# First context block and first Toeplitz half exchange their DMA queues

## The diff under test

The first context block (512 KB) leaves SyncE's queue and is issued by ScalarE after its wait for the first x rows. The first Toeplitz half (1024 KB) takes its place, second on SyncE's queue. No semaphore, buffer or computation changes.

```diff
             sp.dma_start(rows[:, 0:GB, :], x_v[:, 0:GB, :]).then_inc(rows_in, 16)
-            sp.dma_start(win(arena, CTX_AT, [[1, CG]]), ctx_t[0]).then_inc(ctx_in, 16)
+            load_toe(sp, 0)
             sp.dma_start(rows[:, GB:B, :], x_v[:, GB:B, :]).then_inc(others_in, 16)
...
             act.dma_start(gates[:, 1:2], g_ffn.partition_broadcast(P)).then_inc(gates_in, 16)
-            load_toe(act, 0)
             act.wait_ge(rows_in, 16)
+            act.dma_start(win(arena, CTX_AT, [[1, BLK * HD * GB]]), ctx_t[0]).then_inc(ctx_in, 16)
             load_toe(act, 1)
             act.wait_ge(iota_done, 6)
```

## The program it belongs to

```python
# first half: k = v = ctx, q = layernorm(x), 16 heads of 8 rows
kv  = einsum('bhil,bhjl->bijhl', k_, v_)
y   = irfft(rfft(kv, n=2L) * rfft(ssm_kernel, n=2L))[..., :L]
out = y + kv * D[None, None, None, :, None]
out = einsum('bijhl,bhil->bjhl', out, q_)
x = x + tanh(g_xattn[0]) * out
# second half: router, 4 of 8 groups, 6 of 32 experts, and a shared expert
x = x + tanh(g_ffn[0]) * (routed(layernorm(x)) + shared(layernorm(x)))
```

## Baseline

| what | value |
| --- | --- |
| median of 3 runs | 550.84 us |
| profiled execution, its time / its span | 550.49 / 548.6 us |
| busy PE, DVE, POOL, ACT | 81%, 57%, 53%, 37% of the span |
| chain that ended last, by engine | PE 61%, DVE 22%, issue 7%, DMA 4% |
| granted TensorE clock, mean | 0.903 |
| first DVE work on x rows | 7.86 us |
| ACT L444 starts (table load) | 8.28 us |

### One profiled run, no edit

One profiled execution on the slowest core, in us unless ns is written; L12 is line 12 of the kernel. 1 busy time (PEld: TensorE's weight loads), 2 busy tenths in 40 slices (PEclk: granted clock), 3 DMA queues, 4 the chain that ended last, 5 costly groups with the idle time before them and its releaser, 6 DMA issues.

```text
span 548.6 us, 8656 instructions
## 1 busy us (share of the span) xinstructions
PE 445.5 (81%) x2114; PEld 334.4 (61%) x2114; DVE 312.8 (57%) x1163; ACT 203.9 (37%) x522; POOL 288.6 (53%) x224
## 2 busy tenths in 40 slices
PE   0924989798888668646999999999999999999900
PEld 0724767666766456424777777777777777777700
DVE  3999999859968755303444444444444444444307
ACT  3531725533462322002444444444444444444400
POOL 2000038848884752771556566665656566656630
PEclk9985989989988959755999999999999999999965
DMA  7999302222221499983666666566656665666569
GB/s 260 357 302 404 156 32 84 97 87 101 90 98 55 146 257 340 357 292 106 108 116 107 118 110 121 108 118 106 121 108 118 107 121 106 119 108 122 67 145 351
DMA packets 56053, 85.38 MB, mean 156 GB/s; under 512 B 6492, under 2 KB 47676, under 8 KB 55740
## 3 DMA queue, kind: packets, MB, share of 16 engines
q1 hardware_dynamic: 33566, 46.68, 28.8%
q0 software_dynamic: 20160, 28.37, 26.7%
q10 hardware_dynamic: 2270, 9.68, 4.6%
HBM read 44.91 MB, written 39.80 MB: 154 GB/s over the span
## 4 chain that ended last, share of the span: by engine, by line
PE 61%; DVE 22%; issue 7%; DMA 4%; ACT 2%; another core or an unknown queue 2%; SPq 1%; POOL 1%; DVEq 0%; POOLq 0%; ACTq 0%
PE bank L1207 24%; PE bank L1226 17%; DVE arena L658 5%; PE bank L1196 5%; PE bank L1217 4%; PE bank L1069 3%; DVE arena L636 3%; PE bank L1090 3%; DVE arena L666 3%; DMA arena<-token_sums 2%; DVE arena L615 1%; DMA rows<-x 1%; PE bank L1079 1%; PE bank L1040 1%
## 5 line engine op out<-in xcount | busy, mean ns | idle before, releaser
L395 POOL DMA_INDIRECT expert_lists<-payload,slots x96 | 116.7, 1216 | 126.3 <-DVE slots L765 84.3
L1207 PE MATMUL bank<-wgu,work 128*128 x432 | 149.8, 470 | 6.8 <-issue 5.2
L1226 PE MATMUL bank<-wd,work 88*128 x432 | 111.9, 382 | 0.0
L991 DVE TENSOR_TENSOR work<-work,bank 128x176 f32<-128x176 f32 x108 | 36.4, 337 | 128.2 <-ACT work L554 113.6
L1207 PEld LDWEIGHTS bank<-wgu,work 128*128 128x128 f32 x432 | 75.2, 194 | 31.8 <-issue 9.5
L554 ACT ACTIVATE work<-bank 128x176 f32<-128x176 f32 x108 | 34.2, 317 | 125.5 <-PE bank L1207 96.9
L1226 PEld LDWEIGHTS bank<-wd,work 88*128 88x128 f32 x432 | 73.9, 191 | 6.2 <-issue 0.2
L973 DVE COPY work<-bank 128x256 f32<-128x256 f32 x108 | 45.8, 424 | 34.4 <-PE bank L1196 18.6
L410 POOL DMA_INDIRECT token_sums<-q_sb,dest x28 | 43.6, 1558 | 27.2 <-ACT q_sb L569 7.3
L410 POOL DMA_INDIRECT token_sums<-shgu_sb,dest x28 | 43.6, 1559 | 24.8 <-DMA token_sums<-shgu_sb,dest 6.8
L1217 PEld LDWEIGHTS bank<-ident,work 128*88 128x88 f32 x216 | 26.5, 123 | 37.7 <-issue 18.8
(11 more groups left out here) (170 smaller groups left out, 570.1 us busy)
## 6 DMA issues: line engine op xcount, KB each, us to landing
payload<-expert_lists SPq DMA_DIRECT2D x108, 144.5 KB
wgu<-w_gu SPq DMA_DIRECT2D x1, 4928.0 KB, 19.1
wgu<-w_gu ACTq DMA_DIRECT2D x1, 4928.0 KB
expert_lists<-blank SPq DMA_DIRECT2D x1, 4768.5 KB, 25.4
arena<-token_sums SPq DMA_DIRECT2D x8, 512.0 KB, 7.3
wd<-w_down SPq DMA_DIRECT2D x1, 3168.0 KB
token_sums<-blank SPq DMA_DIRECT2D x1, 2304.0 KB, 28.9
arena<-toeplitz ACTq DMA_DIRECT2D x2, 1024.0 KB, 10.5
```

What stands on the lines that cost most here:

```text
L395: nc.gpsimd.indirect_dma_start(lists, bass.IndirectOffsetOnAxis(ap=slots[:, g % 2, b, k:k + 1], axis=0), pay[g % 2][:, b, :], None).then_i ...
L991: nc.vector.tensor_tensor(win(work, H_AT + t % 2 * M, [[1, M]]), win(work, SG_AT + t % 2 * M, [[1, M]]), bank[2 + t % 2][:, M:2 * M], ALU. ...
L1207: last = nc.tensor.matmul(bank[2 + t % 2][:, 0:2 * M], xT_half(t, k), wgu[:, bass.ds(e * WGU_E + k * 2 * M, 2 * M)], start=(k == 0), stop= ...
L1226: last = nc.tensor.matmul(bank[6 + t % 2][:, 0:L], hT_half(t, c), wd[:, bass.ds(e * WD_E + c * L, L)], start=(c == 0), stop=(c == 1))
```

## Timing with the edit

Run time went up by 0.78%.

The changed kernel took 554.5 us (median of 12 runs) against 550.08 us for the kernel before (12 runs, the three of its first measurement among them). The ratio is 1.0078, 95% interval 1.0048 to 1.0106: times 550.08 us that is 4.3 us more, with an interval of 2.6 to 5.8 us. The profiled execution of the changed kernel has a span of 548.3 us and took 550.17 us, less than any of the 12 timed runs (the lowest was 551.52). Sixteen further executions of the changed kernel, without the kernel before beside them, took 549.45 to 557.45 us, median 553.4. So the head of the profiled execution can be read, but its total says nothing about the change.

What follows compares the result with a forecast made beforehand. DVE was taken to bound the kernel where the change acts, with no later wait to absorb a delay. 1.3 us late less 0.8 us early gave about +0.5 us, forecast 551.3 us, range 549.8 to 553.4.

Steps and rivals of the forecast that it cites:

- What bounds the head, and that a delay there is kept: Kernel head: DVE (VectorE) sets the pace, with no wait behind, so what it loses there it keeps.
- When the block lands: First context block on ScalarE's queue, issued at 7.9 us: lands between 12.7 and 14.1, products start 0.6 to 2.0 late.
- The x rows 0.5 to 1 us sooner: First x rows, no longer sharing engines with a Toeplitz half, may land 0.5 to 1 us sooner, moving the head up.
- Both Toeplitz halves in time: Toeplitz loads: the first lands sooner and is needed only at 15.19 us; the second stays ahead of its use.
- The other x rows at risk: Remaining x rows: had 0.9 us of slack, all of which the larger transfer ahead of them may take.
- The slower rival: Context block takes 9.2 us, lands at 17.1, DVE stands 5 us, time 556 us; chance of any slower result 0.14.
- The sum: Whole kernel: 1.3 us late from the block less 0.8 us early from the x rows, about +0.5 us.

## Afterwards

### Why the prediction was wrong

The forecast was 551.3 us, within 549.8 to 553.4, and most likely no change beyond 0.5%. The kernel takes 554.5 us, 0.78% more than before (0.48% to 1.06%).

**The main cause.** The context block arrives after VectorE is ready for it, and the kernel ends later by about as much. VectorE multiplies pairs of the first context block as soon as the first layernorm is done, at 12.1 us. With the change the block lands 2.0 to 3.2 us after that: the products started at 14.09 us in one execution and at 15.28 in another of the same program, before at 12.08. VectorE has no later wait in the head that would absorb this; the first addition into the residual rows, which adds the first group's gated result to x, began 2.02 and 3.20 us late (54.11 us before, 56.13 and 57.31 after). Delaying VectorE there by 5.7 us in the kernel before, with no load touched, made the whole kernel 6.0 us slower (3.8 to 8.2; ratio 1.011, 1.007 to 1.0149), so such a delay is paid about one for one. Seven comparisons side by side, in us:

| kernel | first residual add, against 54.11 | whole kernel |
| --- | --- | --- |
| the change, first measurement | +2.02 | +4.3 (2.6 to 5.8) |
| the change, timed again | +3.20 | +3.0 (1.0 to 5.0) |
| queues exchanged, block issued at 2.3 us | +1.09 | +1.0 (-1.0 to 3.2) |
| queues as before, VectorE held 1.7 us | +1.45 | +1.5 (-0.4 to 3.5) |
| queues as before, VectorE held 5.7 us | +5.41 | +6.0 (3.8 to 8.2) |
| queues exchanged, block as ScalarE's first load | -1.68 | -2.1 (-4.0 to -0.3) |
| the change, gate loads behind | +3.43 | +2.2 (0.4 to 4.0) |

The second column is one execution each against one execution of the kernel before; without any change ahead of them the x rows alone landed up to 0.27 us apart. The third is the ratio times the median of the kernel before timed with it (550.08 us in the first row, 550.69 in the second, sixth and seventh, 547.79 in the others), with its interval.

- **What bounds the head, and that a delay there is kept:** right. It was argued from the chain of waits, and the delay of 5.7 us, which cost 6.0 us (3.8 to 8.2), bears it out.
- **When the block lands:** the step that failed most. It was put between 12.7 and 14.1 us; it came at 14.1 and 15.3, the far end and beyond. The delay of 0.6 to 2.0 us at VectorE was really 2.0 to 3.2. The estimate let the bytes run from the landing of a small gate load, 11.1 us, for 1.6 us alone or 3 us shared. They began at about 11.5 us in both executions and took 2.6 and 3.8 us. That the start nearly fits is luck, as the gate load is not what holds the block: with both gate loads issued later, the first large packets still came 3.5 us after the issue, against 3.6 to 3.7 in the change, and the block landed after 7.1. Part of this is there without a queue ahead, since ScalarE's first packets ran 1.7 us after the first issue of the kernel. For the other 2 us the traces show SyncE's queue filling the engines (0.70 MB from 8 to 10 us, ScalarE's 0.00); whether that causes them is not shown.
- **The x rows 0.5 to 1 us sooner:** wrong. They came 0.09 us sooner, and in the second execution 0.02. Taking the Toeplitz half off ScalarE's queue did not help them, and had nothing to give: in the kernel before that queue had moved 0.01 MB by 8 us, SyncE's 1.22. They did come 2.1 us sooner (7.84 to 5.75 us) when the context block, and not the small skip load, was ScalarE's first load. This credit of 0.8 us turned 1.3 us of forecast delay into half a microsecond.
- **Both Toeplitz halves in time:** right, with 6.8 and 4.3 us to spare in the first execution. **The other x rows at risk:** no; they landed at 18.7 us, sooner than before.
- **The slower rival,** in which the block needs 9.2 us, as a Toeplitz half issued at that moment in the kernel before did, and VectorE stands 5 us: the right direction at too high a price; the block needed 6.3 to 7.4 us, and the total went that way by 3 to 4.3 us.
- **The sum:** +1.3 - 0.8 = +0.5 us was forecast; measured, the two together are +2.0 and +3.2 us, the 0.02 to 0.09 us of the x rows already in them. On the 550.84 us from which the forecast started that gives 552.8 to 554.0 us, so the head accounts for 1.5 to 2.7 of the 3.2 us by which the forecast was off; the rest is open, see below.

**How the cost divides.** With the queues exchanged but the block issued at 2.3 us, VectorE started 1.1 us late. The issue after the x rows adds 0.9 us to 2.1 us to that, by the two executions of the change. So it is not the moved wait alone. Nor does the exchange by itself cost: as ScalarE's first load, ahead of the small broadcasts, the block was in time and the kernel was faster. The 1.1 us come with its place behind them.

The Trainium skill, page "DMA: Bandwidth & Descriptors", section "Issuing engines are not separate DMA queues", says that loads issued from different engines run on the same 16 engines and interleave. The traces agree on the total: 422 GB/s before and 372 after from 10 to 12 us, with no bandwidth gained by the exchange. They add that the bytes are not shared evenly: 0.66 of the 0.81 MB moved from 12 to 14 us were ScalarE's, at 145 packets against 144.

**Still open.** The first measurement, +4.3 us, has an interval that starts at 2.6 us, above the 2.0 us of its own trace and below the 3.2 us of the other execution. Lateness that varies between executions could account for it without another cause, but two traces don't give its mean, and a part may arise elsewhere. The middle of the kernel varies by more than the change costs: the last operation on the tables of the expert tiles started at 224.3 us before, at 223.0 and at 230.0 us in the two executions of the changed kernel, which had the same head but for 1.2 us. From 200 to 260 us, in windows of the first and of the second execution (columns: busy us and count of PE, PEld, DVE, ACT, POOL, then granted TensorE clock, DMA share, GB/s):

```profile
200.00:260.00 60.00, 39.90 (x167) 26.20 (x167) 22.59 (x116) 7.88 (x18) 30.60 (x31) 0.77 0.82 275
```

```profile
200.00:260.00 60.00, 37.91 (x151) 25.43 (x151) 21.83 (x119) 6.90 (x14) 29.74 (x31) 0.67 0.85 293
```

The mean clock of that stretch was 0.77 and 0.67 of 2.4 GHz, a mix of its two levels (1.2 and 2.4 GHz), for the same program. Whether the clock sets the tables apart is not shown: the kernel before had 0.69 there with its tables at 224.3 us. But 7.0 us of difference in the middle are enough to explain how the first profiled execution, at 550.17 us, hid a cost that its head shows plainly.

### What to carry to other kernels

Do not issue a load behind an event that comes only 4 us before its use without pricing it: take it by the whole time from issue to landing that a load of its kind shows under traffic (here 6.3 to 7.4 us for 512 KB), not bytes over bandwidth. Before crediting a load with what another queue gives up, read whether that queue was moving anything at the time; here it was not. In a head bound by one engine, read the first late start in the trace and expect it back in the total, about one for one (5.7 us here cost 3.8 to 8.2). When several loads start together, try the large one that gates the first work ahead of the small broadcasts on its queue; doing so here, with the queues exchanged, beat the kernel before by 2.1 us (0.3 to 4.0).

### What the runs showed of the hardware that was not expected

- Three small broadcasts (8 KB, 0.5 KB and 0.5 KB), issued at 0.75 to 1.8 us, landed at 6.7 to 11.4 us when they led ScalarE's queue, and a 512 KB block (the first context block) issued behind them at 2.3 us landed at 13.2 us. The same block ahead of them, issued at 0.75 us, landed at 5.0.
- The order on ScalarE's queue also moved a load on SyncE's: the 512 KB of x rows took 6.8 to 7.1 us with the 8 KB skip broadcast as ScalarE's first load, and 5.0 us with the context block first. In the first 6 us 0.69 and 1.43 MB moved. Taking the two gate loads away from the start did not bring this (0.71 MB, x rows in 7.6 us). That leaves the skip broadcast at the head, or the want of a large load there, as likely causes; neither was tried alone. The slow stretch did not vanish either: with the context block first, only 0.21 MB moved from 8 to 10 us, against 0.70 in the changed kernel.
- A 512 KB block issued at 7.8 or 8.3 us, while another queue filled the engines, moved nothing for about 3.5 us, in one kernel with nothing else moving on its queue. At the start of the kernel ScalarE's queue needed 1.7 us for its first packets. Once running it took most of the bytes: 0.66 of 0.81 MB from 12 to 14 us at 145 packets of 289, as its packets were the larger ones.
